# Four reorderings in an eight-core decoder: a mask and key products issued later on GpSimd, bias rows issued ahead of their products, one-column group sums moved to even blocks

## The chip, the cores and the metric

One Trainium2 chip, all 8 NeuronCores, one launch. Each core runs the same program on its own rotation of the batch and writes two of the sixteen output batches. The time is device microseconds of the slowest core. Below, PE is TensorE, DVE is VectorE, ACT is ScalarE, POOL is GpSimd and SP is SyncE, which here issues the DMAs.

## The reference, cut to what matters

A post-norm decoder of two layers on x of (16, 128, 128). Every line below is followed by a layer norm of x plus the result:

```python
x = ln(x + L0_attn(x))        # 16 heads of 64, causal softmax
x = ln(x + L0_xattn(x, ctx))  # scan over 128 tokens, W is 128x128 per batch:
                              #   y = sigmoid(W x_t); W += lr * (y x_t^T - y^2 * W)
x = ln(x + L0_ffn(x))         # two gates: grouped product, batch norm over all 2048 tokens,
                              #   gelu, product, softmax, top 32; then x @ weight + bias
x = ln(x + L1_attn(x))        # 16 heads of 8, causal window
x = ln(x + L1_xattn(x, ctx))  # 16 heads of 8, keys and values from ctx; ends in @ Wo.T + bo
x = ln(x + L1_ffn(x))         # 8 experts, best 2
```

The batch norm in L0_ffn needs means over all tokens of all batches, so each core computes the first two lines for all sixteen batches, and only from the third on works on its own two.

## The kernel before

Three parts follow each other. The first is the causal attention for 16 batches (`wide_attention`). The second is `recurrence`: the 128-token scan cut into 16 blocks (`NBLK`) of 8 steps (`C`). The third is `own_batches`, everything after the scan for two batches (`OWN`). Each engine runs its own instruction list in the order in which it is written; semaphores join the lists, and no planner reorders anything. A wait at the head of a list therefore holds everything written behind it on that engine.

**The scan.** In each block k every step s makes one sigmoid on ACT (L1048), a scan instruction on DVE (L1131) that makes the next step's input, and on DVE updates of later rows. POOL makes the gram products `gt` of each step (L809), which DVE adds to the later rows (L1161, L1173). DVE also multiplies the decay coefficients `CF` of all steps so far by 1 - lr y² (L1123); that instruction reads both inputs from SBUF. At a block boundary the coefficients are transposed on PE (L934), copied by ACT (L1040), multiplied with a masked gram (L938, L939), and added by DVE (L1113), which releases the first sigmoid of the next block. POOL's `mask(g)` (L791) multiplies a copied gram by a 0/lr mask. For block 0 the list has `mask(0)` in front of its first `gt`, and it waits for `gram_kept`, which ACT signals after the second step (L1009).

**The batch norm's sums** are collected during the scan. For block m, PE makes two products (`group_products`, L907 and L909) into `terms`; ACT copies them (`keep_terms`, L1020) and squares them. For each four blocks POOL makes the reciprocal deviations, and PE then makes `group_sums(i)` (L917): 8 matmuls whose moving operand has one column. `terms` and the sums lie in the same PSUM bank as the grams of even blocks. In the kernel before, `group_sums` closes the list of odd blocks 7, 11 and 15 on PE, and ACT waits for it (`parts_ready`) before it copies the next gram. In even blocks the PE list ends instead with `beside_steps`: 8 matmuls of zeros (L139) behind each of the last four sigmoids, which only keep PE active.

**After the scan**, in `own_batches`: the batch norm's scale `bsc` (L1650, a DVE product of two 64x1 SBUF tensors) and shift `bbi` (L1651) feed ACT's gelu (L1502), a product (L1358), a maximum (L1654) and top-32 searches on DVE. POOL meanwhile clears tensors, makes `bqu` (L1283), and the key products `KX[1]` (L1286) and values `VA[1]` (L1288) of the cross attention. The FFN ends with `xgt @ ffw` plus the bias row `ffb` (L1369, L1370) in `bank[7]`; DVE adds it at L1696 and normalises (L1599). Meanwhile PE runs ten matmuls of zeros (L139), and then transposes the normalised rows (L1379). Each small attention ends, for each batch, with a transpose (L1430), an ACT copy (L1562), the output product (L1434) and, in the cross attention alone, the bias row `bo` (L1436).

Of the kernel before, what the change touches and what calls it, by code (L numbers as in the profile page):

```python
# [60 lines left out]
def decoder_program(nc, a, out):  # L61
    with ExitStack() as ctx:
# [482 lines left out]
        def recurrence(XTt, YT, group_terms, more_loads):  # L545
# [28 lines left out]
            with ExitStack() as scope:  # L574
# [207 lines left out]
                def _(pool):  # L782
# [9 lines left out]
                                                ALU.mult).then_inc(masked_ready, 1)  # L792

                    def slot(k, j):
                        if k == 0:
                            mask(0)
                        for s in range(C - 2):
                            n = C - 2 - s

                            if s == 0 and k == 0:  # L800
                                pool.wait_ge(gb_kept, 1)
                            if s == 0 and k:
                                pool.wait_ge(g_landed[k % GRING], landed_by(k))
                            pairs = GW[:, k % GRING, s, s + 2:C, :] if k else \
                                GB[:, first[s]:first[s] + B * n].rearrange("p (t b) -> p t b", b=B)

                            pool.wait_ge(y_ready, C * k + s + 1)
                            at = 1 if s == 0 else 0
                            nc.gpsimd.tensor_tensor(gt[:, s % 2, at:n], pairs[:, at:n], fresh(j, s).unsqueeze(1).to_broadcast([P, n - at, B]),  # L809
                                                    ALU.mult).then_inc(gt_ready, 1)  # L810
# [69 lines left out]
                def _(pe):  # L880
# [46 lines left out]
                    def slot(k, j):  # L927
# [18 lines left out]
                        if j == 0:  # L946
                            if after_a_block:
                                transpose_u()
                            if after_a_block:

                                pe.wait_ge(t0_ready, k)
                                pe.wait_ge(ut_kept, k)
                                nc.tensor.matmul(rp[:, :, C:2 * C], uTk[:, 1, :], gm[1][:, 1, :].rearrange("p (t b) -> p b t", b=B),
                                                 start=False, stop=True, skip_group_check=True).then_inc(rpb_ready, 1)
                            grams(k + 1, 1)
                            if k < NBLK - 2:
                                need(pe, terms_kept, k - 2)
                                grams(k + 2, 0)
                            if k >= 2:
                                group_products(k - 2)  # L960
                            if after_a_block:

                                pe.wait_ge(rest_ready, RESTS * k + 1)
                                beside_steps(k, range(4, C))
                            return
# [23 lines left out]
                                         start=False, stop=True, skip_group_check=True).then_inc(rp_ready, 1)  # L989
                        if k >= 3:  # L990
                            group_products(k - 2)
                        if k % 4 == 3 and k > 3:
                            group_sums((k - 7) // 4)

                    blocks(pe, slot)

                @block.scalar
                def _(act):
# [36 lines left out]
                    def slot(k, j):  # L1035
# [9 lines left out]
                        for s in range(C):  # L1045
# [14 lines left out]
                            if s == 1 and k == 0:  # L1060
                                act.wait_ge(wcx_ready, 1)
                                nc.scalar.copy(WCX[:, 1:], terms[:, 0:G2]).then_inc(wcx_kept, 1)
                                keep_gram(0)
                        need(act, terms_ready, k - 1)
                        if k % 4 == 3 and k > 3:
                            act.wait_ge(parts_ready, (k - 7) // 4 + 1)
                        if k < NBLK - 1:
                            keep_gram(k + 1)
                            keep_next(k + 1, 1 - j)
                        if k >= 2:  # L1070
                            keep_terms(k - 2)

                    blocks(act, slot)
# [113 lines left out]
        def own_batches(GP, UP, YT, group_terms, out):  # L1187
# [15 lines left out]
            with ExitStack() as scope:  # L1203
# [60 lines left out]
                def _(pool):  # L1264
# [17 lines left out]
                    pool.wait_ge(w1_landed, W1_LANDED)  # L1282
                    nc.gpsimd.tensor_tensor(bqu[:], umask[:], colb[:, 0:1].to_broadcast([P, NU]), ALU.mult).then_inc(attn[1]["bq"], 1)  # L1283
                    pool.wait_ge(c["kept"], 2)
                    for b in range(OWN):
                        nc.gpsimd.tensor_tensor(KX[1][:, b], K2S[:, b, :].unsqueeze(1).to_broadcast([P, HU, S]),  # L1286
                                                jmask[:].unsqueeze(2).to_broadcast([P, HU, S]), ALU.mult).then_inc(c["keys"], 1)
# [26 lines left out]
                def _(pe):  # L1314
# [43 lines left out]
                        ins = nc.tensor.matmul(bank[0][:, 2 * b:2 * b + 2, :], XA[:, b, :], LW[:], start=True, stop=True)  # L1358
                    ins.then_inc(g["lg"], 1)

                    pe.wait_ge(g["xg"], OWN)
                    for b in range(OWN):
                        ins = nc.tensor.transpose(bank[1][:, b, :], xg[:, b, :], ident[:])
                    ins.then_inc(g["xt"], 1)

                    pe.wait_ge(g["xgt"], 1)
                    pe.wait_ge(c["kept"], 2)
                    for b in range(OWN):
                        nc.tensor.matmul(bank[7][:, b, :], xgt[:, b, :], ffw[:], start=True, stop=False)  # L1369
                        ins = nc.tensor.matmul(bank[7][:, b, :], ones1[:], ffb[:], start=False, stop=True)  # L1370
                    ins.then_inc(g["y"], 1)

                    def transpose_rows(l):
# [10 lines left out]
                    for i in range(2):  # L1384
# [9 lines left out]
                        for k in range(UNITS + 6):  # L1394
# [31 lines left out]
                            if k in OUTPUT_AT:  # L1426
# [2 lines left out]
                                pe.wait_ge(s["on"], NU * b + NU)  # L1429
                                nc.tensor.transpose(bank[5][:, b, :], ON[:, b, :], ident[:]).then_inc(s["ot"], 1)  # L1430

                                pe.wait_ge(s["ots"], b + 1)
                                need(pe, s["res"], b)
                                ins = nc.tensor.matmul(bank[6][:, b, :], OT[:, b, :], w(3), start=True, stop=(i == 0))  # L1434
                                if i == 1:
                                    ins = nc.tensor.matmul(bank[6][:, b, :], ones1[:], bo[:], start=False, stop=True)  # L1436
                                ins.then_inc(s["y"], 1)

                    transpose_rows(norms[2])
# [509 lines left out]
```

## Time and profile before

| What | Value |
|---|---|
| Median of 3 runs | 522.26 us (521.57 to 523.5) |
| Profiled execution | 522.92 us |
| Its span, slowest core (core 0) | 521.1 us |
| Spans of the 8 cores | 511.7 to 521.1 us |
| PE busy | 448.7 us (86%) |
| DVE busy, ACT busy | 383.1 us each (74%) |
| POOL busy | 179.1 us (34%) |
| First sigmoid of the scan, first matmul after the scan (core 0) | 247.33 us, 390.10 us |

All rows below are of core 0 in the profiled execution, and times count from its first instruction. A row gives the start, the busy time (of all instructions merged into it, with their count after x), the engine, the line of the kernel, the operation, and out<-in with partitions x elements. A bracket at its end is how long that engine had been idle and what ended the wait. "PEclk" is the clock granted to TensorE: 1.00 is 2.4 GHz and 0.50 is 1.2 GHz.

### The profile page before, as it was taken

To read this page: it belongs to the slowest core of one execution; us is meant where nothing else is said; L and a number is where in the kernel's file an instruction comes from. 1 tells how busy PE (TensorE), PEld (TensorE's weight loads), DVE (VectorE), ACT (ScalarE), POOL (GpSimd) and SP (SyncE) were. 2 spreads that over 40 slices of the span, in tenths; PEclk is the share of its full clock that TensorE was granted. 3 is DMA by queue.
4 is the path that set the end of the run, shared out by engine and by line. 5 is a ranking of instruction groups with operands and counts; after the bars stand their busy time and mean duration, and the time that the engine had idled before them with its cause. 6 is when DMAs were issued, how large, how long until landed. Compare 5 with 4: busy or idle time off the path is not lost. (4 is left out here: it accounts for less than half of the span.)

```text
span 521.1 us, 10402 instructions; the slowest of 8 cores (511.7 to 521.1 us)
## 1 busy us (share of the span) xinstructions
PE 448.7 (86%) x2501; PEld 358.2 (69%) x2501; DVE 383.1 (74%) x1904; ACT 383.1 (74%) x1412; POOL 179.1 (34%) x291
## 2 busy tenths in 40 slices
PE   5989999999999999988456978798767498998995
PEld 2767888888888888858245767686755257385894
DVE  1699888899989998947676878787855954353765
ACT  2699999999999999957566666776653665482762
POOL 0135334433443333424444364454434075000000
PEclk9899999999999999999757766777565599596999
DMA  7680000000000000003581223123000000000000
GB/s 227 182 242 2 1 1 1 2 1 1 1 2 0 3 1 1 1 1 88 146 293 47 62 78 92 47 63 117 1 3 0 2 0 2 1 1 0 2 1 11
DMA packets 11444, 22.49 MB, mean 43 GB/s; under 512 B 2524, under 2 KB 7448, under 8 KB 10872
## 3 DMA queue, kind: packets, MB, share of 16 engines
q1 hardware_dynamic: 11240, 21.30, 13.7%
q10 hardware_dynamic: 144, 0.52, 0.4%
q8 instruction: 21, 0.34, 0.3%
q14 instruction: 39, 0.32, 0.2%
HBM read 19.79 MB, written 0.19 MB: 38 GB/s over the span
## 5 line engine op out<-in xcount | busy, mean ns | idle before, releaser
L245 POOL TENSOR_TENSOR a_P<-a_P,a_rl 128x512 f32<-128x512 f32 x64 | 66.6, 1040 | 123.9 <-DVE a_rl L495 123.9
L404 ACT ACTIVATE a_P<-a_E,a_least 128x128 f32<-128x128 f32 x256 | 100.0, 398 | 0.0
L502 DVE CUSTOM_DVE_ANT_0 a_E<-a_sp,causal 128x128 f32<-128x128 f32 x256 | 58.0, 283 | 0.2 <-PE a_sp L146 0.2
L1048 ACT ACTIVATE rec_YC<-rec_PN 128x32 f32<-128x32 f32 x128 | 29.8, 233 | 35.2 <-DVE rec_PN L1131 18.1
L454 DVE TENSOR_TENSOR a_ZL<-a_zp,a_ZH 128x512 fp32r<-128x512 f32 x57 | 39.5, 693 | 18.1 <-ACT a_ZH L390 16.0
L404 ACT ACTIVATION_READ_ACCUMULATOR a_P<-a_E,a_least 128x1 f32 x256 | 49.8, 194 | 0.0
L809 POOL TENSOR_TENSOR rec_gt<-rec_GW,rec_YC 128x80 f32<-128x80 f32 (+2 forms) x90 | 31.3, 348 | 50.5 <-ACT rec_YC L1048 48.6
L521 DVE TENSOR_TENSOR a_PTL<-a_tp,a_PTH 128x512 fp32r<-128x512 f32 x64 | 43.6, 682 | 3.0 <-ACT a_PTH L430 2.8
L533 DVE TENSOR_TENSOR a_OL<-a_op,a_OH 128x512 fp32r<-128x512 f32 x64 | 43.6, 682 | 0.9 <-ACT a_OH L436 0.9
L436 ACT CAST a_OH<-a_op 128x512 fp32r<-128x512 f32 x64 | 37.9, 592 | 5.7 <-PE a_op L146 2.8
L430 ACT CAST a_PTH<-a_tp 128x512 fp32r<-128x512 f32 x64 | 38.0, 594 | 1.6 <-PE a_tp L339 1.6
L339 PE MATMUL a_tp<-ident,a_P 128*128 128x128 f32 x256 | 38.5, 273 | 0.7 <-POOL a_P L245 0.7
L339 PEld LDWEIGHTS a_tp<-ident,a_P 128*128 128x128 f32 x256 | 31.8, 141 | 9.5 <-POOL a_P L245 1.6
L1123 DVE SCALAR_TENSOR_TENSOR rec_CF<-rec_sq,rec_CF 128x16 f32<-128x16 f32 (+3 forms) x126 | 31.6, 251 | 7.1 <-ACT rec_sq L1053 6.6
L390 ACT CAST a_ZH<-a_zp 128x512 fp32r<-128x512 f32 x57 | 33.5, 588 | 2.5 <-PE a_zp L146 2.5
L1131 DVE TENSOR_TENSOR_SCAN rec_PN<-rec_YC,rec_W 128x64 f32<-128x64 f32 x112 | 31.4, 281 | 2.8 <-ACT rec_YC L1048 1.0
L1053 ACT ACTIVATE rec_sq<-rec_YC 128x16 f32<-128x16 f32 x128 | 29.4, 230 | 4.1
L144 PE MATMUL a_op<-a_PTH,a_XSH 128*128 128x512 f32 x64 | 30.8, 481 | 0.6 <-DVE a_PTL L521 0.5
L1267 POOL TENSOR_TENSOR rstd<-rstd,half 128x2 f32<-128x2 f32 x5 | 3.5, 703 | 67.4 <-DVE rstd L1707 63.2
L1123 DVE SCALAR_TENSOR_TENSOR rec_W<-rec_sq,rec_W 128x16 f32<-128x16 f32 (+4 forms) x176 | 26.1, 183 | 0.2
L144 PE MATMUL a_zp<-a_XH,a_MH 128*128 128x512 f32 x57 | 22.9, 402 | 3.7 <-DVE a_ML L448 2.9
L144 PE MATMUL a_yp<-a_OH,a_NH 128*128 128x512 f32 x64 | 25.2, 394 | 0.7 <-DVE a_OL L533 0.7
(375 smaller groups left out, 1345.1 us busy)
## 6 DMA issues: line engine op xcount, KB each, us to landing
rec_GW<-gstore SPq DMA_DIRECT2D x15, 512.0 KB, 3.8
DWT<-in_dwT SPq DMA_DIRECT2D x1, 1664.0 KB, 9.5
GP<-in_gpT SPq DMA_DIRECT2D x1, 1664.0 KB, 11.1
UP<-in_upT SPq DMA_DIRECT2D x1, 1664.0 KB, 17.0
CTXT<-in_ctxT SPq DMA_DIRECT2D x1, 1024.0 KB, 10.1
rec_UT<-XTt SPq DMA_DIRECT2D x1, 1024.0 KB, 6.0
XT<-in_xT SPq DMA_DIRECT2D x1, 768.0 KB, 10.2
rec_UT<-rec_uTk SPq DMA_DIRECT2D x12, 64.0 KB
```

The source lines that it names most:

```text
L144: nc.tensor.matmul(out_ap, lh, rh, start=start, stop=False)
L245: nc.gpsimd.tensor_tensor(Pb[:, n % 3], Pb[:, n % 3], rl[:, n % 2, :].unsqueeze(2).to_broadcast([P, HU, S]), ALU.mult).then_inc(pn_ready, 1)
L339: ins = nc.tensor.transpose(tp[n % 2][:, h, :], Pb[:, n % 3, h, :], ident[:])
L390: nc.scalar.copy(ZH[:, m // 4 % 2, m % 4], z_bank(m)[:]).then_inc(zh_ready, 1)
L404: ins = nc.scalar.activation(Pb[:, n % 3, h, :], Eb[:, n % 2, h, :], ACT.Exp, scale=-1.0, bias=least[:, n % 2, h:h + 1], accum_out=total[: ...
L430: nc.scalar.copy(PTH[:, n % 2], tp[n % 2][:]).then_inc(pth_ready, 1)
L436: nc.scalar.copy(OH[:, n // 4 % 2, :, n % 4, :], op[n % 2][:]).then_inc(oh_ready, 1)
L454: nc.vector.tensor_tensor(ZL[:, m // 4 % 2, m % 4], z_bank(m)[:], ZH[:, m // 4 % 2, m % 4].bitcast(F32), ALU.subtract).then_inc(zl_ready, 1)
L502: ins = nc.vector.tensor_tensor_reduce(Eb[:, n % 2, h, :], sp[n % 2][:, h, :], nmask[:], 1.0, MOST, ALU.add, ALU.min, accum_out=least[:, n ...
L521: nc.vector.tensor_tensor(PTL[:, n % 2], tp[n % 2][:], PTH[:, n % 2].bitcast(F32), ALU.subtract).then_inc(ptl_ready, 1)
L533: nc.vector.tensor_tensor(OL[:, n // 4 % 2, :, n % 4, :], op[n % 2][:], OH[:, n // 4 % 2, :, n % 4, :].bitcast(F32), ALU.subtract).then_in ...
L1123: decay = lambda to, src, m: nc.vector.scalar_tensor_tensor(to, square.to_broadcast([P, m, B]), 1.0, src, ALU.subtract, ALU.mult, reverse0 ...
```

## The change

Six places in four functions:

- POOL's `mask(0)` is issued in front of the fourth step's `gt` of block 0, and not in front of the first.
- `group_sums` for i = 0 and 1 leaves the end of odd blocks 7 and 11 and is issued in even blocks 8 and 12, behind `group_products` and in front of `beside_steps`. The third set stays in block 15.
- ACT waits for `terms_ready` ahead of the gram copy in odd blocks only, and for `parts_ready` just ahead of `keep_terms`.
- POOL waits for the batch norm's scale and shift (`g["bi"]`) before the key products.
- The FFN's bias row is one matmul of 256 columns, issued ahead of the `xg` wait, and opens the accumulation; the two `xgt` products add to it.
- The cross attention's bias row opens its accumulation and is issued ahead of the wait for ACT's copy.

```diff
@@ recurrence, gpsimd
                     def slot(k, j):
-                        if k == 0:
-                            mask(0)
                         for s in range(C - 2):
                             n = C - 2 - s
+                            if k == 0 and s == 3:
+                                mask(0)
@@ recurrence, tensor
                             if k >= 2:
                                 group_products(k - 2)
+                            if k % 4 == 0 and k > 4:
+                                group_sums((k - 8) // 4)
                             if after_a_block:
                                 pe.wait_ge(rest_ready, RESTS * k + 1)
...
                         if k >= 3:
                             group_products(k - 2)
-                        if k % 4 == 3 and k > 3:
-                            group_sums((k - 7) // 4)
-
@@ recurrence, scalar
-                        need(act, terms_ready, k - 1)
-                        if k % 4 == 3 and k > 3:
-                            act.wait_ge(parts_ready, (k - 7) // 4 + 1)
+                        if j == 1:
+                            need(act, terms_ready, k - 1)
                         if k < NBLK - 1:
                             keep_gram(k + 1)
                             keep_next(k + 1, 1 - j)
                         if k >= 2:
+                            need(act, parts_ready, NBLK // 4 - 1 if k == NBLK - 1 else (k - 4) // 4)
                             keep_terms(k - 2)
@@ own_batches, gpsimd
                     pool.wait_ge(c["kept"], 2)
+                    pool.wait_ge(g["bi"], 2)
                     for b in range(OWN):
                         nc.gpsimd.tensor_tensor(KX[1][:, b], K2S[:, b, :].unsqueeze(1).to_broadcast([P, HU, S]),
@@ own_batches, tensor
+                    pe.wait_ge(c["kept"], 2)
+                    nc.tensor.matmul(bank[7][:, TOK, :], ones1[:], ffb[:].unsqueeze(1).to_broadcast([1, OWN, D]),
+                                     start=True, stop=False, skip_group_check=True)
+
                     pe.wait_ge(g["xg"], OWN)
...
                     pe.wait_ge(g["xgt"], 1)
-                    pe.wait_ge(c["kept"], 2)
                     for b in range(OWN):
-                        nc.tensor.matmul(bank[7][:, b, :], xgt[:, b, :], ffw[:], start=True, stop=False)
-                        ins = nc.tensor.matmul(bank[7][:, b, :], ones1[:], ffb[:], start=False, stop=True)
+                        ins = nc.tensor.matmul(bank[7][:, b, :], xgt[:, b, :], ffw[:], start=False, stop=True, skip_group_check=True)
                     ins.then_inc(g["y"], 1)
...
+                                need(pe, s["res"], b)
+                                if i == 1:
+                                    nc.tensor.matmul(bank[6][:, b, :], ones1[:], bo[:], start=True, stop=False)
                                 pe.wait_ge(s["ots"], b + 1)
-                                need(pe, s["res"], b)
-                                ins = nc.tensor.matmul(bank[6][:, b, :], OT[:, b, :], w(3), start=True, stop=(i == 0))
-                                if i == 1:
-                                    ins = nc.tensor.matmul(bank[6][:, b, :], ones1[:], bo[:], start=False, stop=True)
+                                ins = nc.tensor.matmul(bank[6][:, b, :], OT[:, b, :], w(3), start=(i == 0), stop=True)
                                 ins.then_inc(s["y"], 1)
```

## Rows read from the trace of the kernel before

**Rows 1.** Timeline, start of the scan, block 0 (columns as described above)

```profile
247.33 0.25 ACT L1048 ACTIVATE rec_YC<-rec_PN 128x32 f32<-128x32 f32 x1
...
249.10 0.99 POOL L791 TENSOR_TENSOR rec_gm<-rec_graw,rec_same 128x384 f32<-128x384 f32 x1 [4.91 <-ACT rec_graw L1009]
...
250.95 0.23 ACT L1048 ACTIVATE rec_YC<-rec_PN 128x32 f32<-128x32 f32 x1 [1.93 <-DVE rec_PN L1131]
...
251.25 0.35 POOL L809 TENSOR_TENSOR rec_gt<-rec_GB,rec_YC 128x64 f32<-128x64 f32 x1 [0.46 <-ACT rec_YC L1048]
251.32 0.33 DVE L1123 SCALAR_TENSOR_TENSOR rec_CF<-rec_sq,rec_CF 128x32 f32<-128x32 f32 x1
```

**Rows 2.** Timeline of ACT, last sigmoid of block 5, first and third of block 6

```profile
299.29 0.23 ACT L1048 ACTIVATE rec_YC<-rec_PN 128x32 f32<-128x32 f32 x1
...
302.20 0.23 ACT L1048 ACTIVATE rec_YC<-rec_PN 128x32 f32<-128x32 f32 x1 [0.75 <-DVE rec_PN L1113]
...
304.10 0.24 ACT L1048 ACTIVATE rec_YC<-rec_PN 128x32 f32<-128x32 f32 x1 [0.55 <-DVE rec_PN L1131]
```

**Rows 3.** Timeline, boundary of blocks 7 and 8

```profile
316.01 1.02 PE L917 MATMUL rec_gp<-RR,RES 128*64 128x1 f32 x8
...
316.49 0.23 ACT L1048 ACTIVATE rec_YC<-rec_PN 128x32 f32<-128x32 f32 x1
...
316.89 0.99 PE L917 MATMUL rec_gp<-RR,X 128*64 128x1 f32 x8
...
320.01 0.23 ACT L1048 ACTIVATE rec_YC<-rec_PN 128x32 f32<-128x32 f32 x1 [0.75 <-DVE rec_PN L1113]
```

**Rows 4.** Timeline, end of block 8

```profile
324.91 2.02 PE L139 MATMUL rec_np<-still 128*128 128x128 bf16 x32
...
326.96 0.14 PEld L934 LDWEIGHTS rec_ctp<-ident,rec_CF 128*128 128x128 f32 x1 [0.21 <-DVE rec_CF L1123]
```

**Rows 5.** Busy time in stretches: engines PE, PEld, DVE, ACT, POOL, then PEclk, DMA share, GB/s

```profile
316.00:317.90 1.90, 1.90 (x18) 1.88 (x17) 1.43 (x7) 0.93 (x6) 0.51 (x1) 0.50 0.89 257
325.00:326.90 1.90, 1.90 (x33) 1.75 (x31) 1.43 (x7) 1.61 (x10) 0.61 (x3) 0.98 0.03 11
412.00:417.00 5.00, 5.00 (x14) 2.50 (x14) 4.40 (x23) 2.61 (x6) 0.20 (x1) 0.50 0.01 3
...
417.90:440.10 22.20, 20.93 (x127) 15.18 (x127) 11.55 (x81) 16.08 (x46) 16.15 (x14) 1.00 0.01 1
445.90:470.20 24.30, 23.18 (x122) 15.72 (x121) 10.33 (x79) 16.55 (x45) 0.00 (x0) 0.82 0.00 1
```

**Rows 6.** Timeline, after the scan: POOL's list and the batch norm's scale

```profile
397.66 3.14 DVE L1650 TENSOR_TENSOR own_bsc<-own_brs,chan 64x1 f32<-64x1 f32 x1 [0.20 <-POOL own_brs L1277]
397.70 0.25 POOL L1280 MEMSET own_parts<- 128x192 bf16 x1
397.92 0.20 POOL L1283 TENSOR_TENSOR own_bqu<-umask,colb 128x4 f32<-128x4 f32 x1
398.07 2.03 POOL L1286 TENSOR_TENSOR own_KX<-own_K2S,jmask 128x512 f32<-128x512 f32 x2
400.07 0.72 POOL L1288 TENSOR_TENSOR own_VA<-own_V2S,bv 128x256 f32<-128x256 f32 x1
...
403.75 0.69 DVE L1654 TENSOR_REDUCE own_nmx<-own_bank 128x4 f32<-128x512 f32 x1 [2.83 <-PE own_bank L1358]
```

**Rows 7.** Timeline, end of the FFN

```profile
413.41 0.79 PE L1370 MATMUL own_bank<-ffb,own_ones 1*128 1x128 f32 x2
...
415.35 0.42 DVE L1696 TENSOR_TENSOR RES<-own_bank,own_t 128x256 f32<-128x256 f32 x1
...
417.94 0.40 PEld L1379 LDWEIGHTS own_bank<-ident,X 128*128 128x128 f32 x2 [0.45 <-DVE X L1599]
```

**Rows 8.** Timeline, end of the cross attention, first batch

```profile
470.84 0.49 PE L1434 MATMUL own_bank<-W,own_OT 128*128 128x128 f32 x2 [0.35 <-ACT own_OT L1562]
...
471.25 0.48 PE L1436 MATMUL own_bank<-bo,own_ones 1*128 1x128 f32 x2
```

## The prediction

> **What bounds the kernel now.** I read the page's busy table first, then the spans of the cores, then the timeline around the lines of the change. No engine is full over the whole span: PE has 86%, much of it matmuls of zeros, DVE and ACT 74%. Each stage after the first attention is a chain of small dependent instructions, so only time removed from that chain counts. The profiled execution took 522.92 us, 1.8 above its span of 521.1 and 0.7 above the median of 522.26. I make the sum in microseconds of core 0's span and take it off the median. On this kernel about 0.5% (2.6 us) can be told from no change.
>
> Four places matter. In block 0, ACT's first and third sigmoids lie 3.62 apart (247.33 to 250.95), and 1.90 in block 6, whose structure is the same [rows 1, 2]. In between, POOL works on the mask: its `gt` of the first step waits behind it. At the end of block 7, PE's 16 passes of group sums start while the last sigmoid is still to come, and run past it; the boundary takes 3.52 (316.49 to 320.01) against 2.91 without sums (299.29 to 302.20) [rows 2, 3]. After the scan, a DVE product of 64x1 takes 3.14, and ends at 400.80, when POOL's run of instructions ends at 400.79 [rows 6]. The bias rows stand on PE between an ACT copy and the DVE sum [rows 7, 8].
>
> **The mask in block 0.** Without it in front, the first steps should take what block 6 takes: 3.62 - 1.90 = 1.72 saved. But the mask (0.99, alone on its engine [rows 1]) now runs inside the steps, between the third and the fourth `gt`. POOL has the data by then, so it starts right behind the third `gt`. DVE's update of the coefficients comes at the same moment: it began at 251.32, 0.07 behind the start of that `gt`, and ended at 251.65, 0.05 behind its end at 251.60 [rows 1]. Its inputs are both in SBUF, like those of `bsc`, and `bsc` was held through four POOL instructions in a row [rows 6]. I take it that the update is held through the mask as well, with the next step's scan queued behind it on DVE: the whole 0.99 comes back. Net -0.73. The bounds are -1.72 (mask hidden) and -0.4 (the mask and the next `gt`, 0.35, are both waited for: 1.72 - 1.34 = 0.38). Nobody else waits for the mask: its product belongs to the next block.
>
> The Trainium skill weighs against this size. Its page "SBUF — State Buffer" (section "Who interferes with whom") says that a DVE instruction with two SBUF inputs contends with a GpSimd instruction that reads SBUF, not with one that only writes, and that the pair of ports is held for one instruction. By that, `bsc` would have got in during the memset of 397.70, or behind `bqu`; the row shows otherwise, since it got in only behind the last of the run [rows 6]. What the page's rule would make of the time is the first rival below.
>
> **The group sums.** Two odd boundaries, behind blocks 7 and 11, lose 3.52 - 2.91 = 0.61 each (I take block 11 as block 7): -1.22. ACT's wait for `parts_ready` now stands before `keep_terms`; queued behind it is the copy for the next block, but the sums are done long before ACT arrives. The cost is on PE. In blocks 8 and 12 the sums go in front of `beside_steps`, and PE runs its list in order. Block 8's 32 matmuls of zeros took 2.02 from 324.91, so to 326.93, and the transpose that opens the next block followed at 326.96, after an idle time of 0.21 that DVE's last update ended [rows 4]. So there is some 0.1 of slack (0.03 to 0.21). What is put in front delays the zeros, then the transpose, then the next block. The sums took 0.88 to the start of the second half and 0.99 for it: 1.87, at a granted clock of 0.50 [rows 3, 5]. In block 8 the clock was 0.98 at that place [rows 5]. No row shows them at that clock; the bounds are 0.94 (my estimate, half the row, as the clock doubles) and 1.87. I take 1.05, near the lower bound, since the clock in that place was full. Minus the slack, +0.95 each, +1.9 for two. Net +0.7, between -1.2 (all hidden) and +2.5 (2 x 1.87 - 1.22).
>
> **The key products later.** POOL's new wait for the scale and shift stands behind `bqu`, which ends at 398.12. From there POOL reads nothing, so `bsc` ends at about 398.15 instead of 400.80: -2.65. The bounds are -3.1 (all of the 3.14 was the hold) and -2.3 (it takes 0.33 once POOL is still, as the update beside a `gt` did [rows 1]). Queued behind the wait are the key products and values, 2.03 + 0.72 [rows 6], and the later layer norms' powers. They would run from 398.35 to 401.1. The next DVE instruction, the maximum, moves from 403.75 to 401.1 [rows 6]; it reads PSUM, and POOL is done as it begins. If that cover were short, up to 0.3 would return. The key products are first read by the cross attention, whose stage begins at 445.9 [rows 5].
>
> **The FFN's bias row.** PE drops two products of two passes each, 2 x 0.79 busy [rows 7], and adds one of 256 columns while it idles for the top-32 searches. But the sum of DVE started at 415.35, and the last old product had ended at 414.20 [rows 7]: PE was 1.15 early already. The transpose waited 0.45 for DVE's normalised rows [rows 7]. So 0 on core 0; a core whose zeros end later than its rows could gain a little, at most the 1.58 dropped. What the edit does is end the ten matmuls of zeros up to 1.58 earlier, with PE idle before the transpose (a rival, below).
>
> **The cross attention's bias row.** It now runs during ACT's copy. PE idled 0.35 for that copy, and product and row start 0.41 apart (0.49 and 0.48 busy) [rows 8]. So 0.06 remains on the path and 0.35 is saved, for each of two batches: -0.7, between -0.3 (the row is slow at the lower clock, and the product waits for it) and -0.96 (all 0.48 hidden, twice).
>
> **Sum.** -0.73 + 0.7 - 2.65 + 0 - 0.7 = -3.4. The span becomes 517.7, and the time 522.26 - 3.4 = 518.9 us.
>
> **The rivals.**
> - *The port is let go between POOL's instructions.* The update of block 0 gets in ahead of the mask, and only the fourth `gt` is late behind it: I take half of the mask, 0.5, an estimate between 0 and 0.99. The sum is -1.2 + 0.7 - 2.65 - 0.7 = -3.9: 518.4. Against: `bsc` was not let in between four instructions [rows 6]. This is what the page "SBUF — State Buffer" of the Trainium skill (above) says.
> - *The clock is lost before the window attention.* In the kernel before, the clock was 0.50 up to 417.0, while PE ran the products and the zeros, and 1.00 from the transpose on [rows 5]. With the zeros ended earlier, a core may reach the transpose at the lower clock, as it does in the second attention, whose stage took 24.3 at a mean of 0.82, against 22.2 at 1.00 [rows 5]. Price +2.1: 521.0. For it: PE will idle for longer than the row's 0.45 in front of the transpose [rows 7]. Against: PE was busy without a gap for the 5 us from 412.0 [rows 5], and most of that stays.
> - *Both moved pieces are hidden.* The mask slips between DVE instructions and the sums cost nothing in even blocks: -1.72 - 1.22 - 2.65 - 0.7 = -6.3, so 516.0. For it: the zeros of `beside_steps` are waiting filler. Against: they ended 0.03 before the transpose.
> - *The hold of `bsc` isn't POOL's doing*, and the change doesn't do what it says there: 518.9 + 2.65 = 521.5. Against: the two ends agree to 0.01.
> - *Slower: sums and zeros at the lower clock in blocks 8 and 12.* The scan's clock goes up and down between the two levels. Each of the blocks pays 1.87 for the sums and a second 2.02 for zeros at half speed: 2 x 3.89 - 1.22 = +6.6 instead of +0.7, so 518.9 + 5.9 = 524.8. It decides if both blocks, whose zeros had 0.98 in block 8 [rows 5], begin them at 0.50.
>
> **How the numbers follow.** Chances: the forecast 0.47, port let go 0.13, clock lost 0.15, both hidden 0.12, `bsc` not held by POOL 0.07, slower 0.06. The forecast's own range is 517.3 to 520.6. The 80% range takes in the neighbours: 515.5 to 522.0; the unknown bounds (mask -1.72 to -0.4, sums -1.2 to +2.5) lie inside when they don't all fall one way. The limit of faster is 519.65: about 0.72 of the forecast lies below it (0.34), most of the case with the port let go (0.10) and the hidden case (0.12): 0.56. Slower (over 524.9) 0.06, the same 0.38.
>
> **What would show it.** Right: `bsc` at about 0.5; first to third sigmoid of block 0 near 1.9, then a gap to the fourth that is about 1 longer than in other blocks, with a long coefficient update beside the mask; boundaries behind 7 and 11 at 2.9, behind 8 and 12 about 1 longer than before; the output products of the cross attention ending about 0.35 earlier behind their copies. Wrong: no delay of the transpose behind block 8, a mask with no DVE instruction held, or a granted clock of 0.50 in the window attention.

## The result and the profile after

The changed kernel takes 528.08 us (median of 4 runs, 526.8 to 529.6) beside 522.88 for the kernel before: a ratio of 1.0107, with a 95% interval of 1.0077 to 1.0137. It is slower by 1.1%, where 518.9 was forecast, and outside the range of 515.5 to 522.0. Medians below are over all runs of a kernel; the ratios leave disturbed runs out. The mean granted clock and span of the cores, after (three of the eight lines):

```profile
core 0: 524.5 us, clock 0.840
...
core 5: 525.6 us, clock 0.841
...
core 7: 515.0 us, clock 0.869
```

PE's busy time on the slowest core went up, from 448.7 us (core 0, before) to 459.3 us (core 5, after). That is a sign of a slower engine, as the change adds no work. Core 0, whose rows were shown of before, went from 521.1 to 524.5, by stage:

| Stage (core 0) | Before | After | Difference |
|---|---|---|---|
| Start to first sigmoid of the scan | 247.33 | 246.57 | -0.76 |
| Scan, to the first matmul after it | 142.77 | 152.28 | +9.51 |
| `bsc` to the maximum | 6.09 | 3.10 | -2.99 |
| First transpose of the FFN's rows (window attention) to the next layer's | 28.0 | 29.1 | +1.1 |
| That one to the one after (cross attention) | 31.3 | 27.7 | -3.6 |

The rest moved by less than 0.2. What was lost and not given back lies in the scan. There, block 0 became 1.51 shorter and the boundaries behind blocks 7 and 11 (each from the start of the block's last sigmoid to that of the next block's first) 0.61 and 0.54, so some 12 us came in elsewhere: behind blocks 8, 9, 10, 12 and 13. The timeline of core 0 after, end of block 8 and block 9 (PE, and ACT's sigmoids, L1047 in this kernel; L986 is the far product, L984 before):

```profile
321.74 0.53 PE L909 MATMUL rec_gp<-WCX,rec_SQT 128*128 128x1 f32 x2
322.19 1.01 PE L917 MATMUL rec_gp<-RR,RES 128*64 128x1 f32 x8
323.06 0.99 PE L917 MATMUL rec_gp<-RR,X 128*64 128x1 f32 x8
323.15 0.23 ACT L1047 ACTIVATE rec_YC<-rec_PN 128x32 f32<-128x32 f32 x1
323.99 3.60 PE L139 MATMUL rec_np<-still 128*128 128x128 bf16 x32
327.38 0.42 PE L934 MATMUL rec_ctp<-ident,rec_CF 128*128 128x128 f32 x1
329.21 0.23 ACT L1047 ACTIVATE rec_YC<-rec_PN 128x32 f32<-128x32 f32 x1 [0.75 <-DVE rec_PN L1112]
...
330.62 5.99 PE L986 MATMUL rec_rp<-rec_GF,rec_UT 128*128 128x16 f32 x28
...
340.39 0.23 ACT L1047 ACTIVATE rec_YC<-rec_PN 128x32 f32<-128x32 f32 x1 [0.75 <-DVE rec_PN L1112]
```

Busy time in stretches of the same core (engines PE, PEld, DVE, ACT, POOL, then PEclk, DMA share, GB/s):

```profile
313.50:345.50 32.00, 26.67 (x132) 23.39 (x132) 20.59 (x134) 18.09 (x94) 11.94 (x29) 0.50 0.26 75
322.19:324.00 1.81, 1.81 (x18) 1.79 (x17) 1.33 (x8) 1.51 (x10) 0.62 (x2) 0.50 0.05 18
324.00:327.40 3.40, 3.40 (x34) 3.40 (x33) 0.56 (x3) 0.32 (x3) 1.14 (x2) 0.50 0.01 2
```

In the kernel before, the clock was full while block 8's zeros ran, and they took 2.02 [rows 4, 5]. Just ahead of them it was not:

```profile
323.00:324.90 1.90, 1.90 (x7) 1.29 (x6) 1.90 (x17) 1.37 (x9) 0.71 (x3) 0.50 0.92 281
```

It rose at 325.1, 0.2 behind the start of the zeros. Now the sums take the place behind the second group product, 2.0 long, and the zeros behind them run 3.60, at a granted clock of 0.50. The transpose (L934) starts 4.23 behind the last sigmoid's start (323.15 to 327.38), and the boundary takes 6.06 (323.15 to 329.21), where the same one took 2.53 before. The clock does not rise for 32 us. So block 9 has its 28 far products at half speed too (5.99, where they took 3.34), and its boundary takes 5.44 instead of 2.91. The same pair follows the second set of sums: 6.26 behind block 12, 5.17 behind 13.

Not every core pays all. Behind block 8, cores 0, 1, 2 and 5 took 6.06, the other four 3.07 to 3.42; behind block 12, all took 5.5 to 6.3. Core 4 shows what the luckier ones had (PE, end of block 8):

```profile
320.03 0.53 PE L909 MATMUL rec_gp<-WCX,rec_SQT 128*128 128x1 f32 x2
320.49 0.63 PE L917 MATMUL rec_gp<-RR,RES 128*64 128x1 f32 x8
320.98 0.61 PE L917 MATMUL rec_gp<-RR,X 128*64 128x1 f32 x8
321.51 1.96 PE L139 MATMUL rec_np<-still 128*128 128x128 bf16 x32
```

Here the clock was full as the sums ran (0.63 and 0.61 for eight, beside 1.01 and 0.99 on core 0). They cost 1.02 (320.49 to 321.51), which is what the forecast had put in for every core.

The other parts, on core 0. Block 0 (sigmoids, POOL's `gt` L809 and mask L791, DVE's coefficient update L1122):

```profile
248.44 0.23 ACT L1047 ACTIVATE rec_YC<-rec_PN 128x32 f32<-128x32 f32 x1 [0.18 <-DVE rec_PN L1130]
248.75 0.36 POOL L809 TENSOR_TENSOR rec_gt<-rec_GB,rec_YC 128x64 f32<-128x64 f32 x1 [0.88 <-ACT rec_YC L1047]
248.82 0.34 DVE L1122 SCALAR_TENSOR_TENSOR rec_CF<-rec_sq,rec_CF 128x32 f32<-128x32 f32 x1
249.07 0.99 POOL L791 TENSOR_TENSOR rec_gm<-rec_graw,rec_same 128x384 f32<-128x384 f32 x1
249.38 0.23 ACT L1047 ACTIVATE rec_YC<-rec_PN 128x32 f32<-128x32 f32 x1 [0.34 <-DVE rec_PN L1130]
249.69 0.43 DVE L1122 SCALAR_TENSOR_TENSOR rec_CF<-rec_sq,rec_CF 128x48 f32<-128x48 f32 x1
...
250.36 0.23 ACT L1047 ACTIVATE rec_YC<-rec_PN 128x32 f32<-128x32 f32 x1 [0.37 <-DVE rec_PN L1130]
```

The update of 248.82 ends at 249.16, 0.09 after the mask has started: it was not held through the mask. Only the next one waits, to 250.12, where the mask ends at 250.06 (0.43, and 0.21 for the same update in block 1), and the steps around it take 0.94 and 0.98. After the scan, POOL's list and `bsc` (L1652 here):

```profile
406.34 0.21 POOL L1278 MEMSET own_VA<- 128x32 f32 x2
406.42 0.15 DVE L1652 TENSOR_TENSOR own_bsc<-own_brs,chan 64x1 f32<-64x1 f32 x1 [0.20 <-POOL own_brs L1276]
406.45 0.25 POOL L1279 MEMSET own_parts<- 128x192 bf16 x1
406.49 0.20 DVE L1653 SCALAR_TENSOR_TENSOR own_bbi<-own_bgd,own_brs,chan 64x1 f32<-64x1 f32 x1
406.68 0.19 POOL L1282 TENSOR_TENSOR own_bqu<-umask,colb 128x4 f32<-128x4 f32 x1
406.85 2.04 POOL L1286 TENSOR_TENSOR own_KX<-own_K2S,jmask 128x512 f32<-128x512 f32 x2
...
409.52 0.69 DVE L1656 TENSOR_REDUCE own_nmx<-own_bank 128x4 f32<-128x512 f32 x1 [2.82 <-PE own_bank L1358]
```

`bsc` takes 0.15 in place of 3.14 [rows 6], beside two memsets. The FFN's end, the stages behind it with the first transpose, and the first batch of the cross attention's end:

```profile
417.00:423.60 6.60, 5.04 (x13) 2.32 (x14) 5.45 (x30) 3.38 (x7) 0.71 (x1) 0.63 0.02 4
423.70:452.80 29.10, 26.67 (x137) 18.00 (x138) 13.53 (x92) 16.74 (x48) 16.85 (x15) 0.88 0.00 1
452.80:480.50 27.70, 25.34 (x137) 16.85 (x137) 12.28 (x90) 16.72 (x47) 0.70 (x1) 0.93 0.00 1
```

```profile
423.71 0.59 PE L1381 MATMUL own_bank<-ident,X 128*128 128x128 f32 x2 [1.44 <-DVE X L1601]
```

```profile
474.73 0.48 PE L1436 MATMUL own_bank<-bo,own_ones 1*128 1x128 f32 x2
474.83 0.27 ACT L1564 COPY own_OT<-own_bank 128x128 f32<-128x128 f32 x1 [2.12 <-PE own_bank L1432]
475.15 0.49 PE L1438 MATMUL own_bank<-W,own_OT 128*128 128x128 f32 x2
475.68 0.29 DVE L1730 TENSOR_TENSOR RES<-own_bank,X 128x128 f32<-128x128 f32 x1 [1.49 <-PE own_bank L1438]
```

PE now idles for 1.44 in front of the transpose. The window attention's stage takes 29.1 at 0.88: the clock was full at the transpose and 0.50 from 425.3 to 428.7. The next one runs at 0.93 and takes 27.7. The bias row now lies beside ACT's copy, where it stood behind the product [rows 8].

### The profile page after: what moved, and what is told of

It is laid out like the page before. It is cut to its first block and busy times, and to the rows that moved or that the text cites. A ratio compares the mean times of both kernels' runs of the same rounds, so it can differ in the third digit from the quotient of the medians.

```text
span 525.6 us, 10402 instructions; the slowest of 8 cores (515.0 to 525.6 us)
## 1 busy us (share of the span) xinstructions
PE 459.3 (87%) x2499; PEld 369.4 (70%) x2499; DVE 380.6 (72%) x1904; ACT 383.1 (73%) x1412; POOL 179.1 (34%) x291
## 5 line engine op out<-in xcount | busy, mean ns | idle before, releaser
L1047 ACT ACTIVATE rec_YC<-rec_PN 128x32 f32<-128x32 f32 x128 | 29.8, 233 | 32.2 <-DVE rec_PN L1130 14.7
L809 POOL TENSOR_TENSOR rec_gt<-rec_GW,rec_YC 128x80 f32<-128x80 f32 (+2 forms) x90 | 31.2, 347 | 57.4 <-ACT rec_YC L1047 55.5
L1122 DVE SCALAR_TENSOR_TENSOR rec_CF<-rec_sq,rec_CF 128x16 f32<-128x16 f32 (+3 forms) x126 | 31.8, 253 | 7.2 <-ACT rec_sq L1052 6.7
L986 PEld LDWEIGHTS rec_rp<-rec_GF,rec_UT 128*128 128x128 f32 x192 | 30.3, 249 | 1.6 <-issue 1.6
L986 PE MATMUL rec_rp<-rec_GF,rec_UT 128*128 128x16 f32 x192 | 30.0, 302 | 1.4 <-DMA rec_UT<-rec_uTk 1.4
L139 PE MATMUL rec_np<-still 128*128 128x128 bf16 x256 | 24.2, 281 | 2.9 <-DVE rec_W L1172 2.9
L1122 DVE SCALAR_TENSOR_TENSOR rec_W<-rec_sq,rec_W 128x16 f32<-128x16 f32 (+4 forms) x176 | 26.2, 183 | 0.2
## 6 DMA issues: line engine op xcount, KB each, us to landing
GP<-in_gpT SPq DMA_DIRECT2D x1, 1664.0 KB, 12.5
UP<-in_upT SPq DMA_DIRECT2D x1, 1664.0 KB, 16.8
```

What stands on the lines that cost most here:

```text
L986: ins = nc.tensor.matmul(rp[:, b, :], UT[:, b, :], GF[:, C * k + C:C * k + 3 * C, b], start=False, stop=False, skip_group_check=True)
L1122: decay = lambda to, src, m: nc.vector.scalar_tensor_tensor(to, square.to_broadcast([P, m, B]), 1.0, src, ALU.subtract, ALU.mult, reverse0 ...
```

## The experiments

| Kernel | Median, us | Ratio to before, 95% interval |
|---|---|---|
| The change | 528.08 | 1.0107 (1.0077 to 1.0137) |
| e1, sums alone | 530.63 | 1.0192 (1.0145 to 1.0240) |
| e2, all but the sums | 518.71 | 0.9933 (0.9908 to 0.9958) |
| e3, sums behind the zeros | 518.63 | 0.9926 (0.9898 to 0.9954) |
| e4, as e2 without the FFN's row | 518.15 | 0.9925 (0.9898 to 0.9953) |
| e5, sums with 40 columns | 520.55 | 0.9958 (0.9928 to 0.9987) |
| e6, as e3, weight loads last | 517.46 | 0.9914 (0.9894 to 0.9934) |
| e7, mask alone | 524.26 | 1.0018 (1.0001 to 1.0035) |
| e8, key products alone | 519.67 | 0.9941 (0.9917 to 0.9964) |
| e9, as e4, weight loads last | 517.32 | 0.9892 (0.9869 to 0.9914) |
| e10, as e9, sums in a gap of PE | 515.65 | 0.9869 (0.9843 to 0.9894) |
| e11, key products and cross attention's row | 518.71 | 0.9924 (0.9902 to 0.9946) |
| e12, mask, weight loads last | 521.12 | 0.9977 (0.9960 to 0.9995) |

**Which part costs it: e1 and e2.** e1 is the kernel before with the diff's hunks of the group sums alone; e2 is the changed kernel with the same hunks taken back.

> The kernel before with the moved group sums alone (even blocks 8 and 12, ahead of the matmuls of zeros). Theory 1, clock: with the sums ahead of the zeros TensorE stays at 1.2 GHz from block 8 on, so that the zeros and the far products of blocks 9 and 13 run at half speed too. Boundaries behind 8, 9, 12, 13 near 6.1, 5.4, 6.2, 5.2 us on most cores, as in the changed kernel; about +9 us on the slowest core: 531 to 533. Theory 2, queue: only the time of the sums (1.0 to 1.9 us in each of two blocks) stands in front of the transposes, less 0.6 at each of the two odd boundaries: 523 to 525, and the zeros run at the clock that they had.

> The changed kernel with the group sums put back to odd blocks (mask, key products and both bias rows stay moved). Theory 1 and 2 alike: block 0 keeps its gain of 1.5 us, the batch norm's scale its 3.0, the cross attention some 0.7; 522.9 - 5.2 = 517.7, between 515.5 and 519.5. If the loss of the changed kernel comes from elsewhere (the window attention's start at the lower clock, or far products that wait for a transfer in block 3), it stays above 521.

The sums alone cost 1.9%, or 10.0 us of the 522.5 of before, a little less than the first theory's 531 to 533. Boundaries behind 8, 9, 12 and 13 were 6.06, 5.42, 6.25 and 5.17 on five cores. Without them the change gains 0.7%. The sums are the whole loss, and the other parts together gain.

**Order, not work: e3.**

```diff
                             if k >= 2:
                                 group_products(k - 2)
-                            if k % 4 == 0 and k > 4:
-                                group_sums((k - 8) // 4)
                             if after_a_block:
                                 pe.wait_ge(rest_ready, RESTS * k + 1)
                                 beside_steps(k, range(4, C))
+                            if k % 4 == 0 and k > 4:
+                                group_sums((k - 8) // 4)
                             return
```

> The changed kernel with the group sums in the same even blocks, but behind the matmuls of zeros. In front of the next block's transpose stands the same work on TensorE. Theory 1, clock: the zeros begin as early as in the kernel before and raise the clock as there, so the sums cost 1.0 to 1.9 us at each of two boundaries and no more: 518.5 to 521. Theory 2, queue: as the changed kernel, 527 to 529.

PE has the same instructions ahead of the transpose as in the changed kernel, in another order. Core 0, end of block 8:

```profile
320.80 1.95 PE L139 MATMUL rec_np<-still 128*128 128x128 bf16 x32
322.67 0.63 PE L917 MATMUL rec_gp<-RR,RES 128*64 128x1 f32 x8
323.16 0.60 PE L917 MATMUL rec_gp<-RR,X 128*64 128x1 f32 x8
323.70 0.33 PE L934 MATMUL rec_ctp<-ident,rec_CF 128*128 128x128 f32 x1
```

Here the clock has risen when the zeros begin, and stays through the sums. On five cores it rose well into the zeros, as on core 2:

```profile
320.84 2.29 PE L139 MATMUL rec_np<-still 128*128 128x128 bf16 x32
```

Boundaries behind 8 were 3.4 to 3.7, against 2.5 to 3.1 in the kernel before, and behind 9 2.9 to 3.1. So the delay alone costs about 1 behind block 8, and the clock isn't put off there. Behind 12 six cores took 3.4 to 4.0. Cores 5 and 7 took 4.85, and 4.36 behind 13: the rise came near the end of block 12's zeros, which took 3.25. As the delay eats what the odd boundaries gain, this version is no faster than the one with the sums left in place (e2).

**The products themselves: e5.** The sums stay where the change put them, and each product moves the same column 40 times.

```diff
...
-    ins = nc.tensor.matmul(term_sums[:, v, i:i + 1], U2[:, m] if v else UU[:, m, 2:], RR[:, m, v:v + 1],
+    at, wide = G2 + 8 + 2 * i + v, 40 if i < 2 else 1
+    ins = nc.tensor.matmul(gp0_rest[0:G2, at:at + wide], U2[:, m] if v else UU[:, m, 2:],
+                           RR[:, m, v:v + 1].to_broadcast([P, wide]),
```

> The changed kernel with its sums where it put them (blocks 8 and 12, in front of the zeros), each of the 16 products with a moving operand of 40 equal columns where it had one; the first column is the result. Same instructions, same place, same wait for the transpose, only more columns. Theory 1 (one-column products in front of the zeros let the granted clock stay at 0.50; what matters is how little they move through PE): the clock rises again in blocks 8 and 12; boundaries behind them 3.4 to 3.8 and behind 9 and 13 2.91, the sums take about 1.2 as in the version with the sums behind the zeros; scan near 144, time about 519. Theory 2 (any delay of the zeros by some 1.9 us lets the clock go, whatever is in the way): boundaries behind 8, 9, 12 and 13 stay at about 6.1, 5.4, 6.2 and 5.2 on most cores, time about 528. Rival: the sums themselves become slower with 40 columns at 0.50, then the boundary behind 8 is above 6.2.

520.55 in place of 528.08. On core 4 the clock rose during the sums of block 8 (L918 here), the first half slow and the second fast:

```profile
320.29 0.53 PE L909 MATMUL rec_gp<-WCX,rec_SQT 128*128 128x1 f32 x2
320.75 0.99 PE L918 MATMUL rec_gp<-RR,RES 128*64 128x40 f32 x8
321.57 0.64 PE L918 MATMUL rec_gp<-RR,X 128*64 128x40 f32 x8
322.14 1.96 PE L139 MATMUL rec_np<-still 128*128 128x128 bf16 x32
```

The second theory (any delay of the zeros) falls: same count, same place, 0.99 for the first half as with one column. Half of the first theory's numbers missed: behind block 8 the boundaries were 3.1 to 3.7 on seven cores (5.34 on the eighth), but behind block 12 four cores still took 5.5 to 5.6. Behind 13 it was 2.9 to 3.4 everywhere, so the clock was back there. With wide sums the rise came by the end of the zeros in both blocks on all eight cores. In the changed kernel it did so on four cores in block 8 and on one in block 12; on the others it stayed away, mostly for more than a block.

That e5 met the clock at a luckier moment is no answer. The boundary behind block 4, long before any sums, tells two kinds of cores apart. In the changed kernel and e1, nine cores took over 2.6 there, and these nine are the ones with 6.06 behind block 8; the other seven had 3.07 to 3.42. In e3 five cores took over 2.6 and had 3.6 to 3.7 behind block 8. In e5 four did, and three of these had 3.6 to 3.7.

**The mask's missing gain: e7, e12 and e6.** e7 is the diff's first hunk alone. e12 adds to it, and e6 adds to e3:

```diff
                     for k in range(GFIRST + 1, GRING + 1):
                         window(k)
-                    for dst, name in more_loads:
-                        sp.dma_start(dst[:], a[name]).then_inc(moe_landed, 16)
 ...
                     window(FAR + GRING)
+                    for dst, name in more_loads:
+                        sp.dma_start(dst[:], a[name]).then_inc(moe_landed, 16)
```

> The kernel before with the later mask alone. Prediction on record: -0.73. By the changed kernel's trace the first to the eighth sigmoid of block 0 take 5.95 where they took 7.46, so -1.5 on each core; if the stall of block 3 takes it back on the slowest core (it was 2 to 4 there in the runs with the mask), the time is 521.5 to 523.5, no faster than before, and some cores show block 3 over 9.5. Without such a give-back: 521.0.

> The kernel before with the later mask and the weight loads behind the last window, no other part. The mask alone gave 524.26 with 1.5 less in block 0 on every core. Theory (the weight loads in front of UT's stores cost the slowest core what the mask saves): no block 3 above 9.4, 521.0 (ratio 0.997). Rival (the spread between the cores in the following blocks comes from the clock's phase, not from the loads): 522 to 524 again, with no block 3 stalled.

> The changed kernel with the sums behind the zeros of the same even blocks, and the two weight loads of 1664 KB (GP, UP) moved on SP's queue from in front of the coefficient rows' stores (UT) to behind the last window of the scan. Theory 1 (the stall of block 3 on some cores is UT's store waiting for these loads in the DMA queues, and it costs the slowest core): no core's block 3 is over 9.3 (with the loads in front: up to 12.6 and 12.8), PE never waits over 0.5 for UT there, the slowest core is 2 to 3 us shorter: about 516 (ratio near 0.988). Rival: UT waits for the windows' loads, not for the weights: the stall stays and the time is 518.6. Rival on the other side: the loads now end later and collide with the stage after the scan or are waited for at the group products of own batches: 519 to 522.

In e7 every core had block 0 shorter by 1.5, and the kernel was not faster. The slowest core, 7, lost it again in block 3, which took 10.25 where it takes 9.01 in the kernel before. Its PE wait, and SP's queue ahead of it:

```profile
274.91 0.59 PE L984 MATMUL rec_rp<-rec_GF,rec_UT 128*128 128x16 f32 x4 [1.02 <-DMA rec_UT<-rec_uTk]
```

```profile
256.58 0.44 SPq L865 DMA_DIRECT2D GP<-in_gpT  x1
257.06 0.43 SPq L865 DMA_DIRECT2D UP<-in_upT  x1
257.87 9.56 SPq L872 DMA_DIRECT2D rec_UT<-rec_uTk  x2
```

Two weight loads of 1664 KB each, 12.5 and 16.8 us to landing on the changed kernel's page, are issued just ahead of the coefficient rows (`UT`) that block 3's far products read. In the kernel before, no core waited for these rows in the scan's first half. In e7 cores 1 (0.27), 5 (0.78) and 7 did, in the changed kernel cores 3 (2.45), 5 (1.44) and 7 (0.20). With the mask moved and the loads in front, every profile has two to four such cores (the change, e2, e3, e4, e5, e7); with the mask in its old place there is one short wait in four profiles (e1, 0.32; none in the kernel before, e8 and e11). With the loads last (e6, e9, e10, e12) no core waited. The mask then shows: e12 is at 0.9977, below e7's interval. That the later loads gain nothing by themselves was not tried; it is argued from the kernel before, where nothing waits for these rows. The time is the slowest core's, so a stall on one or two cores is enough to hide a gain that all eight have. The alternative, that the clock's phase (when in the scan a core's clock rises and falls) makes the spread, may hold for what is left, which is not shown: e6 has no such stall and its median is 1.2 below e3's (0.0012 in the ratio), not 2 to 3, inside both intervals.

**The rest: e4, e8, e11, e9.** e4 takes the FFN's row back from e2. e8 is POOL's one added wait on the kernel before, and e11 adds the cross attention's row to that. e9 is e4 with the loads last.

> As the kernel with the sums put back, and the FFN's bias row also put back behind its products (mask, key products and the cross attention's bias row stay moved). If the earlier end of the zeros costs the clock at the start of the window attention, that stage (first transpose to the next stage's first transpose) goes from about 29.5 back to 28.0 us and the kernel is about 1.5 us faster than the one with the row moved: 515.5 to 517. If the next stage gives it back (it started at full clock in the changed kernel), the same within 0.5 us.

> The kernel before with the later key products alone. From the changed kernel's trace: scale to maximum 6.09 to 3.10, -3.0 on every core, nothing given back: 519.5 (ratio 0.9943). The rival from the prediction, that what waits behind (the gelu's product, POOL's values) takes the place of the hold, would leave it at 521 to 522.5. No core's block 3 is over 9.3, as in the kernel before.

> The kernel before with the later key products and the cross attention's bias row, no other part. -2.98 for the first (the chip gave 0.9941) and -0.7 for the second, on each core: 518.9 (ratio 0.993). If the mask with its stall is worth nothing on the slowest core, this equals the version with the mask as well (518.15); if the mask is worth its 1.5, this is 1.5 slower than that.

> The later mask, the later key products and the cross attention's bias row, with the group sums and the FFN's bias row as before, and the two weight loads behind the last window. If the stall of block 3 was the loads' and cost the slowest core: 516.0 to 516.6 (the same kernel with the loads in front took 518.15, its slowest core was on average 3.5 above the mean of its cores, without the stall some 2). If the rest of the spread between the cores comes from elsewhere (the phase of the granted clock), 517.5 to 518.5.

The key products alone give 0.9941, 3.1 us, and `bsc` to the maximum took 3.1 on every core: nothing was given back. The cross attention's row adds 0.0017, within the intervals, beside 0.4 for each batch in the trace. e4 and e2 can't be told apart. They differ by the FFN's row alone: with it (e2) the window attention's stage took 27.6 to 29.8, on average of the cores 28.9, and without it (e4) 27.6 to 28.4, on average 27.8. From the first transpose to the one two stages later the averages were 56.8 and 55.8. In another pair, with other differences too, they were 56.3 with the row (e6) and 56.8 without (e9). So the row loses about 1 in the first stage, and whether the next gives it back stays open. e11 equals e4: with the loads in front, the mask is worth nothing. e9 came out between its two cases (0.9892 is 516.7 on its before of 522.36). Beside e4 (0.9925) the loads' move gave 0.0033, though the intervals overlap, and some spread between the cores stays.

**A version that beats both: e10.** The sums leave the odd blocks, and ACT's wait for them there goes too. Eight products each go into PE's wait for ACT's copy of U in blocks 8, 10, 12 and 14.

```diff
...
                             if after_a_block:
                                 transpose_u()
+                            if k >= 8:
+                                need(pe, terms_kept, k - 2)
+                                group_sums((k - 8) // 4, (k % 4 // 2,))
...
```

> As e9, with the sums of 7 and 11 taken from the odd blocks and put, eight products each, into PE's wait for the copy of U in blocks 8, 10, 12 and 14 (some 1.1 idle there, at the lower clock, where eight products take 0.9 to 1.0). Theory 1 (light products cost the clock only where they stand between the full products and the zeros): boundaries behind 7 and 11 at 2.91, no longer boundaries behind 8, 10, 12 and 14, time 0.5 to 1.2 below e9. Rival (light products anywhere ahead of the zeros of a block put the rise off): boundaries behind these blocks above 4 on several cores and a time above e9 by 2 or more.

Core 4, block 8 (the sums are L916, the product that waits for the copy L956):

```profile
315.27 0.42 PE L944 MATMUL rec_utp<-ident,rec_U 128*128 128x128 f32 x1
315.63 1.01 PE L916 MATMUL rec_gp<-RR,RES 128*64 128x1 f32 x8
316.82 0.77 PE L956 MATMUL rec_rp<-rec_gm,rec_uTk 128*128 128x128 f32 x2 [0.18 <-ACT rec_uTk L1060]
...
320.19 1.97 PE L139 MATMUL rec_np<-still 128*128 128x128 bf16 x32
```

They fill a wait that is 1.13 long in the changed kernel. The zeros run at full clock on this core; on six others the rise comes during them (2.2 to 2.3 for block 8's). The boundaries behind 7 and 11 are 2.91, those behind 8, 10 and 12 2.4 to 2.7, and those behind 14 2.5 on four cores and 3.2 to 3.3 on four (e9: 2.5 on three, 3.2 to 3.3 on five). So the rival, that light products anywhere ahead of the zeros put the rise off, falls for eight of them in this place; sixteen there were not tried. At 515.65 it is 1.3% below the kernel before. Its interval overlaps with e9's; the boundaries, on all eight cores, tell them apart.

## Why the prediction was wrong, step by step

- **The group sums: the step that failed.** "I take 1.05, near the lower bound, since the clock in that place was full." It was full while the zeros ran, in a kernel without sums in front of them; that row (325.00 to 326.90) told of the clock after its rise at 325.1, and the sums now stand in the stretch where it rises, at 0.50 up to there. Other cores of the kernel before had shown that the rise can come late: in block 12 the zeros took 2.8 to 3.3 on five of the eight, where core 0's took 2.01. On core 4 they met a full clock and cost 1.02, as forecast. Where the rise was still due (core 0), it did not come. The price was 3.53 behind block 8 and 3.73 behind 12, and 2.53, 2.26 and 0.66 behind 9, 13 and 10, which the forecast had not looked at: 12.7 on core 0 against +1.9. What in the one-column products keeps the rise away stays open. The upper bound of +2.5 for the term was a bound on delay alone. The odd boundaries' -0.61 each were right (-0.61 and -0.54 on core 0).
- **The rival on the slower side** had the mechanism, zeros and sums at 0.50 in both blocks, and with it the boundaries of 8 and 12: 2 x 3.89 forecast, 7.26 measured over before. It left out the odd blocks that follow (2.53 + 2.26), the larger part of why it has 524.8 and not 528.08. Its chance of 0.06 was too small for a point that the row could not exclude.
- **The mask: mis-sized, and its gain lost later.** -0.73 was forecast, block 0 gave -1.51 on every core. The step "the update is held through the mask as well" failed: 0.21 came back (1.72 - 1.51) and not 0.99, as only the next update ran into the mask's end, 0.43 where it takes 0.21 in block 1. The result lies between the rivals of the port let go (-1.2) and of the hidden mask (-1.72). The update of 248.82 got in behind one `gt` and was done 0.09 into the mask. The page "SBUF — State Buffer" of the Trainium skill ("Who interferes with whom") has, for DVE's two-port modes, whoever issues first take the shared pair of ports "for the whole instruction". A hold of one instruction's length fits both updates here (the second was done 0.06 behind the mask's end), and not `bsc` in [rows 6]. But "Nobody else waits for the mask" ended the thought too early: an earlier block 0 brings block 3's reads of `UT` forward to loads that did not move (e7, e12).
- **The key products: right, at the edge of the size.** -2.65 forecast, -2.99 measured, within the bounds of -3.1 to -2.3. The two memsets that still run beside `bsc` did not hold it (0.15). The same section of the Trainium skill's page "SBUF — State Buffer" says of a GpSimd instruction that only writes that it does not contend with such a product.
- **The FFN's row: 0 in the sum, and the rival of the lost clock came about in part.** PE idled 1.44 before the transpose, the clock fell 1.6 behind it, and the stage took 1.1 more on core 0 (+2.1 in the rival). What that rival lacked is the next stage, which on core 0 then ran at 0.93 and not 0.77. Over the eight cores it is not shown that this pays the loss back (e2, e4).
- **The cross attention's row: right in place and size.** -0.7 forecast. From the copy's start to DVE's addition it is 0.85 in the first batch (475.68 - 474.83) where it was 1.25, and 1.45 in the second where it was 1.87: -0.82.
- **The sum.** Without the sums' term, the forecast's parts make -4.1 and the rows -5.3; e2 measured 0.9933, or -3.5, and the slowest core of its profile had the stall of block 3 (11.3 for the block). Core 0's scan grew by 9.51 with the mask's -1.51 in it, so the moved sums cost 11.0 net there, and that alone decides the sign.

## What to carry to other kernels

A row that shows a full clock tells of the place behind the rise. Before putting work into a stretch in front of it, price the case that the rise does not come, over every stage up to the next one that could bring it back, and prefer the place behind the work with which the clock rose, or an idle gap ahead of it (e3, e10). The gap is the better of the two: e3 is no faster than the sums left where they were. When a saving lies early in a kernel with transfers in flight, list which later reads it brings forward, and to which transfer; and judge it by the slowest of the cores, not by the one whose rows you read.

## What had not been expected of the hardware

- Sixteen one-column products, 2.0 us of PE time, went with a clock at 0.50 for 32 us on core 0, through 3.40 us of zeros without a gap (busy 3.40 of 3.40), while with the same zeros directly behind the group products the clock had risen at their start or rose during them in block 8 on all eight cores (e3). With 40 columns each, in the same 0.99 for eight at that clock, the rise came by the end of the zeros on every core. Which property of the products counts was not tried.
- The same program met both cases on different cores of one execution (6.06 on four cores, 3.07 to 3.42 on four). On the latter the clock had risen by 0.24 into the sums at the latest; on the former it was still 0.50 then, and stayed so.
- `bsc` starts 0.20 behind the same POOL instruction in both kernels, beside the same memsets, and takes 3.14 with reading instructions queued right behind [rows 6] and 0.15 with a wait between. Why it was held from its start, through more than one instruction, stays open; that moving the key products ends the hold is shown (e8).
